# q and k of two heads from seven block products instead of eight, with block sums on GpSimd

## The diff under test

q of two heads of one batch is a 2 x 2 product of blocks of 128: the two heads' weight columns by the two halves of the features, and the two halves of the features by the two halves of the rows; k likewise. Before, eight block products make it (four matmuls of 256 columns for q, four for k). The change makes it from seven, in Winograd's order of Strassen's scheme: four products add up in one bank (`add_r1`), and the bank is read by ScalarE with the bias after every one of them into another quarter of the result (`read_r1`); three products go to a second bank (`add_r2`), and VectorE adds what stands there to those quarters. Sums of blocks of the weights and of the rows are made ahead by GpSimd. The first four heads of a stage are still made directly. A pair of heads is spread over the loop's turns of two heads, and is complete four heads ahead of its use. To free a bank, both halves of the output projection go to one bank, and VectorE adds them in one instruction. Some buffers share memory with masks and other tiles, and the loads of two masks and a memset move behind the wide stages.

```diff
 HEADS = UNITS * H1
-KQ_BANK, T_BANK, PV_BANK, V_BANK, Y_BANK = 2, 4, 6, 7, [3, 5]
+KQ_BANK, SUM_BANK, Y_BANK, T_BANK, PV_BANK, V_BANK = 2, 5, 3, 4, 6, 7
 K1 = T + 1
...
+PAIRS = HEADS // 2
+DIRECT = 4
...
-        kT1 = flat[:, 0:2 * K1].rearrange("p (h k) -> p h k", h=2)
+        w_sum = flat.rearrange("p (x s w d) -> p x s w d", x=2, s=4, w=2)
...
-        qT1 = pT[:, 10, :].rearrange("p (h q) -> p h q", h=2)
+        oT1 = pT[:, 10:12, :].rearrange("p a (h q) -> p (a h) q", h=2)
+
+        qk1 = pT[:, 4:9, :].rearrange("p a t -> p (a t)")[:, 0:4 * (T + K1)].rearrange("p (n t) -> p n t", n=4)
+        h_sum = [m[:, i, :].rearrange("p (s t) -> p s t", s=4) for m in (mask_a, mask_m) for i in range(2)]
+        n = 4 * K1 + 2048
+        c_sum = [v_four[:, i, :, :, :].rearrange("p a b c -> p (a b c)") for i in range(2)] + [
+            pT[:, 9, :], flat[:, n:n + 512]]
+        c_sum = [x.rearrange("p (s t) -> p s t", s=4) for x in c_sum]
...
+        def pair(m):
+
+            return m // (2 * B), m // 2 % B, m % 2, m - DIRECT // 2
+
+        def heads_at(m, h, t):
+
+            return qk1[:, (2 * m + h) % 4, 0:2 * T].rearrange("p (w t) -> p w t", w=2)[:, :, t * P:(t + 1) * P]
...
+
+            sp.wait_ge(sem("b_r1"), end("b12", "b_r1"))
+            load(mask_m[:, 0, :], a["mask_2"], "s_m2")
+            mask_load(a2, "2c", 0, end("a0", "a_max"))
...
                 def kq(n):
                     u, h = divmod(n, H1)
                     g, b = divmod(u, B)
-                    out = bank[KQ_BANK]
-                    if n % (B * H1) == 0:
+                    out = bank[SUM_BANK if n == 2 else KQ_BANK]
+                    if n == 0:
                         weights("c_qkv", g, 16)
-                    if g == 0 and h == 0:
                         rows_turned(pe, before, b)
-                    pe.wait_ge(sem("b_kq"), st.at("b_kq", 0, n))
+                        pe.wait_ge(sem("b_r1out"), st.at("b_r1out", 0))
+                    elif n == 2:
+                        pe.wait_ge(sem("b_r2out"), st.at("b_r2out", 0))
+                    pe.wait_ge(sem("b_kq"), st.at("b_kq", 0, n - 1 if n == 3 else n if n < 2 else 1))
...
+
+                def blocks(m, w):
+
+                    g, b, x, _ = pair(m)
+                    at = [slice((2 * x + h) * P, (2 * x + h + 1) * P) for h in range(2)]
+                    src = ctxT if w else hT
+                    return (lambda h, k: g_qkv[g % 2][:, w, k, at[h]], lambda s: w_sum[:, x, s - 1, w, :],
+                            lambda k, t: src[:, b, k, t * P:(t + 1) * P],
+                            lambda s: (c_sum if w else h_sum)[b][:, s - 1, :])
+
+                def add_r1(m, step):
+
+                    g, b, x, i = pair(m)
+                    pe.wait_ge(sem("b_r1out"), st.at("b_r1out", 0, 4 * i + step))
+                    if step == 0 and i == 0:
+                        pe.wait_ge(sem("b_kq"), st.at("b_kq", 0, DIRECT))
+                    if step == 0 and b == 0 and x == 0:
+                        weights("c_qkv", g, 16)
+                    if step == 0 and g == 0 and x == 0:
+                        rows_turned(pe, before, b)
+                    if step == 1:
+                        pe.wait_ge(sem("b_wsum"), st.at("b_wsum", 0, 2 * g + x + 1))
+                        pe.wait_ge(sem("b_hsum"), st.at("b_hsum", 0, B if g else b + 1))
+                        if i == 0:
+                            pe.wait_ge(sem("b_csum"), B)
+                    for w in range(2):
+                        wt, ws, xt, xs = blocks(m, w)
+                        one, two = [(wt(0, 0), xt(0, 0)), (ws(2), xs(2)), (ws(3), xs(3)), (wt(1, 1), xs(4))][step]
+                        last = mm(bank[KQ_BANK][:, w * P:(w + 1) * P], one, two, start=(step == 0 and w == 0),
+                                  stop=(step == 3), skip_group_check=True)
+                    last.then_inc(sem("b_r1"), 1)
+
+                def add_r2(m, step):
+
+                    g, b, x, i = pair(m)
+                    pe.wait_ge(sem("b_r2out"), st.at("b_r2out", 0, 3 * i + step))
+                    if step == 0 and i == 0:
+                        pe.wait_ge(sem("b_kq"), st.at("b_kq", 0, DIRECT))
+                    for w in range(2):
+                        wt, ws, xt, xs = blocks(m, w)
+                        one, two = [(wt(0, 1), xt(1, 0)), (ws(1), xs(1)), (ws(4), xt(1, 1))][step]
+                        last = mm(bank[SUM_BANK][:, w * P:(w + 1) * P], one, two, start=(step < 2 and w == 0),
+                                  stop=(step != 1), skip_group_check=True)
+                    last.then_inc(sem("b_r2"), 1)
...
                 def scores(n):
-                    pe.wait_ge(sem("b_kq"), st.at("b_kq", 0, n + 1))
+                    if n < DIRECT:
+                        pe.wait_ge(sem("b_kq"), st.at("b_kq", 0, n + 1))
+                    else:
+                        i = pair(n // 2)[3]
+                        pe.wait_ge(sem("b_r1out"), st.at("b_r1out", 0, 4 * (i + 1)))
+                        pe.wait_ge(sem("b_r2out"), st.at("b_r2out", 0, 3 * (i + 1)))
                     pe.wait_ge(sem("b_exp"), st.at("b_exp", 0, n))
                     for q in range(QT):
-                        mm(bank[q][:, 0:K1], qT1[:, n % 2, q * P:(q + 1) * P], kT1[:, n % 2, :],
+                        mm(bank[q][:, 0:K1], qk1[:, n % 4, q * P:(q + 1) * P], qk1[:, n % 4, T:T + K1],
                            start=True, stop=True).then_inc(sem("b_scores"), 1)
...
-                        last = mm(bank[Y_BANK[q]][:, 0:D], oT1[:, n % H1, q * P:(q + 1) * P], g_o[g % 2][:, h, :],
-                                  start=(h == 0), stop=(h == H1 - 1 and not with_key))
+                        last = mm(bank[Y_BANK][:, q * D:(q + 1) * D], oT1[:, n % H1, q * P:(q + 1) * P], g_o[g % 2][:, h, :],
+                                  start=(h == 0 and q == 0), stop=(h == H1 - 1 and not with_key), skip_group_check=True)
...
                 values(0, 1)
                 if j == 1:
                     pe.wait_ge(sem("m_out"), end("m0", "m_out", B))
+                kq(2)
+                kq(3)
                 for n in range(HEADS):
+                    m = n // 2 + DIRECT // 2
...
-                    if n + 2 < HEADS:
-                        kq(n + 2)
+                    if n % 2 == 0:
+                        if n and m <= PAIRS:
+                            add_r2(m - 1, 2)
+                        if m < PAIRS:
+                            add_r1(m, 0)
+                    elif m < PAIRS:
+                        add_r1(m, 2)
+                        add_r2(m, 1)
...
+                    if m < PAIRS:
+                        if n % 2 == 0:
+                            add_r1(m, 1)
+                            add_r2(m, 0)
+                        else:
+                            add_r1(m, 3)
...
+                def read_r1(m, step):
+
+                    g, b, x, i = pair(m)
+                    act.wait_ge(sem("b_r1"), st.at("b_r1", 0, 4 * i + step + 1))
+                    h, t = [(0, 0), (0, 1), (1, 1), (1, 0)][step]
+                    to, at = heads_at(m, h, t), g * H1 + 2 * x + h
+                    if step == 0:
+
+                        act.wait_ge(sem("b_scores"), st.at("b_scores", 0, 2 * (2 * m - 2)))
+                        for y in range(2):
+                            nc.scalar.activation(qk1[:, (2 * m + y) % 4, 2 * T:T + K1], col(f"key{j}", at + y), ACT.Copy)
+                    for w in range(2):
+                        last = nc.scalar.activation(to[:, w, :], bank[KQ_BANK][:, w * P:(w + 1) * P], ACT.Identity,
+                                                    bias=col(("bq", "bk")[w] + str(j), at))
+                    last.then_inc(sem("b_r1out"), 1)
...
-                kq(1)
+                for n in range(1, DIRECT):
+                    kq(n)
...
-                    if n + 2 < HEADS:
-                        kq(n + 2)
+                    if m < PAIRS:
+                        read_r1(m, 2 * (n % 2))
                     if h == 0 and u > UNITS - B:
                         learned_weights(u - (UNITS - B) - 1)
+                    if m < PAIRS:
+                        read_r1(m, 2 * (n % 2) + 1)
...
-                    for q in range(QT):
-                        xq = x_rows[:, b * QT + q, :]
-                        last = v.tensor_tensor(xq, bank[Y_BANK[q]][:, 0:D], xq, ALU.add)
-                    last.then_inc(sem("b_yout"), 1)
+                    xb = x_rows[:, both(b), :]
+                    v.tensor_tensor(xb, bank[Y_BANK][:, :].rearrange("p (q d) -> p q d", q=QT), xb, ALU.add)\
+                        .then_inc(sem("b_yout"), 1)
...
+                def add_r2(m, step):
+
+                    i = pair(m)[3]
+                    dve.wait_ge(sem("b_r1out"), st.at("b_r1out", 0, 4 * i + (1, 3, 2)[step]))
+                    dve.wait_ge(sem("b_r2"), st.at("b_r2", 0, 3 * i + step + 1))
+                    to = heads_at(m, *[(0, 0), (1, 1), (0, 1)][step])
```

(121 more changed lines are left out.)

## The computation

```python
def _cross_attention(q_in, kv_in, wq, bq, wk, bk, wv, bv, wo, bo, bias_k, bias_v):
    # B, S, D = 4, 256, 256; H, K = 16, 128
    qh = (q_in @ wq + bq).reshape(b, q_len, H, K)
    kh = (kv_in @ wk + bk).reshape(b, t, H, K)
    vh = (kv_in @ wv + bv).reshape(b, t, H, K)
    kh = jnp.concatenate([kh, jnp.broadcast_to(bias_k, (b, 1, H, K))], axis=1)
    vh = jnp.concatenate([vh, jnp.broadcast_to(bias_v, (b, 1, H, K))], axis=1)
    logits = jnp.einsum('bqhk,bthk->bhqt', qh, kh) / sqrt(K)
    weights = jax.nn.softmax(logits, axis=-1)
    ctx = jnp.einsum('bhqt,bthk->bqhk', weights, vh).reshape(b, q_len, H * K)
    return ctx @ wo + bo

h = _layer_norm(x, ln1_scale, ln1_offset)
x = res + _cross_attention(h, xf_1, ...)      # wide stage 1
h = _layer_norm(x, ln2_scale, ln2_offset)
x = res + _cross_attention(h, xf_2, ...)      # wide stage 2; xf_1 and xf_2 are the same array
```

## The kernel as it stood

| what | value |
| --- | --- |
| time, median of 3 runs | 1532.59 us (1530.67 to 1536.9) |
| the profiled execution's own time | 1532.62 us |
| span of the profile | 1530.8 us |
| PE busy | 1467.0 us, 96% |
| PEld busy | 1131.2 us, 74% |
| DVE busy | 914.4 us, 60% |
| ACT busy | 900.7 us, 59% |
| POOL busy | 140.9 us, 9% |
| PE busy in 300 to 500 us, inside the first wide stage | 200.00 of 200.00 us |
| granted TensorE clock there | 1.00 |

### Its profile

How to read it: one execution, slowest core, us unless ns; L and a number is a source line. 1 busy time by engine, 2 the same in 40 slices (tenths; PEclk the granted TensorE clock), 3 DMA queues, 4 the chain that set the end, 5 groups by cost and what they waited for, 6 DMA issues and landing times.

```text
span 1530.8 us, 28652 instructions
## 1 busy us (share of the span) xinstructions
PE 1467.0 (96%) x9824; PEld 1131.2 (74%) x9824; DVE 914.4 (60%) x3306; ACT 900.7 (59%) x2807; POOL 140.9 (9%) x171
## 2 busy tenths in 40 slices
PE   7999999999999999999999999999899998999996
PEld 5766688878787877787878787878666666866664
DVE  4777832445454555554545454531899996158997
ACT  5878934444344344444444343433899997379996
POOL 2010011000000000100000000011222322012200
PEclk9999999999999999999999999999999999999999
DMA  7000003001010100101001000000100100000000
GB/s 297 2 2 1 31 35 124 1 28 36 1 63 1 48 15 1 63 1 49 15 1 64 1 1 0 1 0 1 56 1 9 36 15 8 1 1 9 15 2 22
DMA packets 10879, 40.66 MB, mean 27 GB/s; under 512 B 2416, under 2 KB 2672, under 8 KB 8688
## 3 DMA queue, kind: packets, MB, share of 16 engines
q1 hardware_dynamic: 10736, 38.82, 7.0%
HBM read 37.77 MB, written 1.05 MB: 25 GB/s over the span
## 4 chain that ended last, share of the span: by engine, by line
PE 66%; ACT 17%; DVE 4%; issue 3%; DVEq 0%; POOLq 0%; ACTq 0%; POOL 0%
ACT probs L1000 11%; PE bank L829 7%; PE bank L810 7%; PE bank L843 7%; PE bank L802 7%; PE bank L789 7%; PE bank L792 7%; PE bank L769 5%; PE bank L758 5%; ACT pT L1008 5%; PE bank L818 4%; PE bank L603 2%; PE bank L587 1%; DVE probs L1265 1%; DVE probs L1247 1%
## 5 line engine op out<-in xcount | busy, mean ns | idle before, releaser
L1000 ACT ACTIVATE probs<-probs,negmax 128x256 f32<-128x256 f32 (+1 forms) x640 | 349.4, 559 | 41.7 <-DVE negmax L1265 41.1
L1081 ACT ACTIVATE pT<-bank 128x512 f32<-128x512 f32 x128 | 76.4, 597 | 388.0 <-PE bank L818 388.0
L603 PEld LDWEIGHTS bank<-ident,probs 128*128 128x128 f32 x1536 | 167.6, 141 | 119.4 <-ACT probs L1000 60.3
L603 PE MATMUL bank<-ident,probs 128*128 128x128 f32 x1536 | 226.1, 280 | 28.8 <-ACT pT L1008 17.5
L1410 DVE TENSOR_REDUCE stats<-bank 128x1 f32<-128x257 f32 x256 | 108.5, 425 | 212.2 <-PE bank L810 211.2
L1265 DVE CUSTOM_DVE_ANT_0 probs<-bank,mask_a 128x256 f32<-128x256 f32 (+1 forms) x384 | 173.8, 508 | 28.6 <-PE bank L587 23.8
L1008 ACT ACTIVATE pT<-bank 128x512 f32<-128x512 f32 x288 | 170.9, 595 | 6.9 <-PE bank L603 6.7
L829 PE MATMUL bank<-pT,probs 128*128 128x256 f32 x512 | 132.7, 381 | 2.7 <-ACT pT L1081 2.7
L810 PE MATMUL bank<-kT,pT 128*128 128x257 f32 x512 | 132.7, 382 | 0.6 <-ACT pT L1064 0.6
L1000 ACT ACTIVATION_READ_ACCUMULATOR probs<-probs,negmax 128x1 f32 x640 | 132.7, 207 | 0.0
L1072 ACT ACTIVATE probs<-bank,stats 128x257 f32<-128x257 f32 x256 | 118.4, 473 | 3.5 <-DVE stats L1413 3.5
(11 more groups left out here) (111 smaller groups left out, 2472.0 us busy)
## 6 DMA issues: line engine op xcount, KB each, us to landing
w_m<-in_w SPq DMA_DIRECT2D x6, 1024.0 KB, 6.9
g_qkv<-in_g SPq DMA_DIRECT2D x4, 1536.0 KB, 7.0
q_res<-in_g SPq DMA_DIRECT2D x4, 1536.0 KB, 6.3
w_qkv<-in_w SPq DMA_DIRECT2D x3, 768.0 KB, 4.3
g_bv<-in_gbv SPq DMA_DIRECT2D x8, 256.0 KB, 7.0
g_o<-in_go SPq DMA_DIRECT2D x4, 512.0 KB, 3.4
q_res<-in_go SPq DMA_DIRECT2D x4, 512.0 KB, 3.5
rows<-in_rows SPq DMA_DIRECT2D x1, 1664.0 KB, 14.0
```

The costliest lines, as they stand in the source:

```text
L603: last = nc.tensor.transpose(out[:, n * P:(n + 1) * P], probs[:, u % PROBS, q * T + t * P:q * T + (t + 1) * P], ident[:, :])
L1000: last = nc.scalar.activation(s, s, ACT.Exp, bias=negmax[:, u % PROBS, k:k + 1], scale=-1.0, accum_out=sums[:, tile % 2, q, j * c.res + r: ...
```

## Timing with the edit

The edit hardly moved the run time (-0.17%).

The changed kernel takes 1529.89 us (median), the kernel before 1532.59 us: 2.7 us less, a ratio of 0.9983 with a 95% interval of 0.9977 to 0.9989. That lies within 0.5% and inside the forecast range; the likeliest time given, 1524 us, was 6 us too low.

The account below looks back on a forecast made before the run. TensorE was taken to set the time in the two wide stages. 1532.6 - 20 (shorter products) + 5 (short cover) + 3 (stage ends) + 3 (bank reads) = about 1524 us, range 1511 to 1546.

Parts of the forecast that it names:

- GpSimd's sums have a pair or two of lead: Wide stages: GpSimd's block sums are made a pair or two ahead of their use; no time was added for them.
- The gain of the short products: Wide stages, TensorE: 28 short instructions a pair save 0.29 to 0.46 us; 60 pairs give 17 to 28, taken as 20.
- a shortfall of 0.05 us a head: Product with v waiting for ScalarE's copy of the transposes: some 5 us over some 112 of the 128 heads.
- reads of the shared bank: Later steps of a pair wait for ScalarE's two reads of the same bank behind the exponentials: 3 us allowed.
- VectorE's extra adds: Wide stages: VectorE's added work falls into its idle time; no time was added for it.
- The ends of the stages: Two heads at each wide stage's end lose the work that covers ScalarE's copy: some 3 us.
- The strongest way to slower: Each of a pair's four bank handovers to ScalarE leaves TensorE standing 0.2 us: 48 us against 20 saved, 1561 us.

## Review

### Why the prediction was right in its gain and wrong in its sum

**The main cause.** The change saves the time on TensorE that was forecast, but it puts 24 block sums, 12.9 us of GpSimd, in GpSimd's queue ahead of one small instruction, the power in the norm of the first batch's rows (128 x 2 elements), which TensorE's next work in the first MLP needs at once. In the changed kernel the operand of that power was ready at 213.94 us and the power began at 219.57; TensorE stood 3.01 us and then ran 3.4 us at a granted clock of 0.50. The MLP grew from 59.39 to 64.28 us. With nothing changed but GpSimd's order, so that the power stands ahead of the sums, it had 59.39 us again and the kernel took 1525.08 us, where 1524 us were forecast. With the same sums put into the kernel from before the change, and no other edit, its MLP took 64.24 us and the kernel 4.8 us more.

**The step that failed** is "GpSimd's sums have a pair or two of lead". It looked at who waits for the sums. Nobody in the loop does: their readers come one or two pairs later. In the wide stages no wait of TensorE's ended with GpSimd. The step did not look at who waits for GpSimd behind the sums, and so put the sums at nothing; they cost 4.9 us. GpSimd was 9% busy before the change, but a part of its little work, the power, lay on TensorE's path here, and it did not get past the sums that were issued ahead of it. Ahead of the second wide stage the changed kernel itself issues the power before the sums, and there TensorE waits for no row of the norm. The Trainium skill, "PSUM — Partial Sum Buffer", section "Engine vs sequencer instructions", says that GpSimd's queue is strictly first in, first out; the trace agrees, the power started within 0.04 us of the last sum's end (219.57 and 219.61).

**The gain of the short products: right.** Forecast were 0.107 to 0.113 us an instruction of 128 columns, and 20 us in all. Measured is 0.112 us, 28 of them 3.13 us against 3.46, 0.33 us a pair and 20 us for 60 pairs. Full loads of weights behind products of half the length did not slow TensorE below that pace.

**The loop's waits: right in kind, too small.** Forecast were a shortfall of 0.05 us a head in the cover of ScalarE's copy, and 3 us for reads of the shared bank, 8 us together. By the turns of the loop, the first 60 of a stage went from 349.2 to 344.7 us, 4.5 us, where the pace alone gives 30 x 0.33 = 10 us. So 5.5 us a stage, 11 us in all, came back as waits. The shortfall in most turns was 0.06 to 0.07 us. That 0.05 came so near was luck in part: the forecast set 0.86 to 0.90 us of cover against 0.86 us of standing, which leaves nothing; the product behind an uncovered copy takes 0.10 us more than its pace, and that was not counted. VectorE's extra adds were said to fall into idle time; in every fourth turn one of them made its copy of v late by another 0.07 us. With the output projection put ahead of the product with v, turns that had lost 0.06 to 0.14 us lost nothing, so in these it was the short cover and not the handing over of the bank; the projection of each unit's first head then waited for the only output bank, which took back most of it.

**The ends of the stages: smaller than forecast.** Forecast were 3 us for two heads at each stage's end that lose their cover. The last three turns of a stage in fact fell by 1.75 us, as the q and k of two heads are made at the stage's start instead; there the first transposes come 2.65 us later. That is a loss of 0.9 us a stage, 1.8 us in all.

**The strongest way to slower**, TensorE standing at each of four handovers of the bank, 48 us, came only in the first turn of a stage, where TensorE stood 1.38 us for ScalarE's read of the bank and the turn took 0.7 us longer than before. After it no turn lost more than 0.2 us to all its waits together. A pair is begun four heads ahead of its use and not, as said above the diff, complete by then; but its last add ended 4.2 us ahead of the scores that read it (511.70 and 515.93 us).

**The sum, as measured:** 20 saved, 11 lost in the loop, 1.8 at the stages' ends, 4.9 in the MLP, 2.3 us left; the median shows 2.7. Without the MLP's part the forecast of some 8.5 us less would have been met (1533.26 to 1525.08 us, 8.2), partly by luck: the loop lost 3 us more than forecast and the ends of the stages 1.2 us less.

### What to carry to other kernels

Before work is put on an idle engine, list what that engine does already and who waits for it, and put the new work behind the small urgent instructions in its queue: 4.9 us hung on the order of a few lines. A stand of TensorE costs more than its length when the clock falls after it, here 1.9 us on top of 3.0. And when work that hides another engine's latency is made shorter, look at what it hid: here 1.73 us of products became 0.89 us and left the end of a copy of ScalarE's uncovered in most turns, and of 0.33 us saved a pair 0.15 were left.

### What the runs showed of the hardware

After 3.01 us without a matmul the granted clock went from 1.00 to 0.50 for 3.4 us in the changed kernel, and after 2.98 us in the kernel before with the sums alone; with the power first TensorE did not stand there, and the clock stayed at 1.00. The Trainium skill, "TensorE: Matmul & The Clock Gate", section "HAM oscillation — how this bites in real kernels", describes a kernel whose array starts cold again after each wait for a DMA, and counts the loss as half of the throttled stretch; the trace agrees with that share within 0.2 us: the MLP lost 1.9 us beside the stand (64.28 - 59.39 - 3.01), and half of 3.4 us is 1.7.

VectorE's tiny instruction for the mean square (128x2) took 0.47 us beside GpSimd's sums and 0.17 us with GpSimd idle, in the run with the power first, and 0.43 us in the kernel before with the sums alone. The cause was not tried by itself.
